# First units of two projections left unfinished for their last four steps, other PSUM banks for them, and tail pieces two chunks later

**Trace summary.** One profiled execution on the slowest core, in us unless ns is written; L12 is line 12 of the kernel. 1 busy time (PEld: TensorE's weight loads), 2 busy tenths in 40 slices (PEclk: granted clock), 3 DMA queues, 4 the chain that ended last, 5 costly groups with the idle time before them and its releaser, 6 DMA issues.

```text
span 2711.8 us, 37389 instructions; the slowest of 8 cores (2703.2 to 2711.8 us)
## 1 busy us (share of the span) xinstructions
PE 2609.6 (96%) x13153; PEld 1291.0 (48%) x13384; DVE 1223.8 (45%) x1849; ACT 596.3 (22%) x843; POOL 346.7 (13%) x755
## 2 busy tenths in 40 slices
PE   6999999997999999999999999999999999999995
PEld 5544444445444455444554445444464444644442
DVE  5315554335246444364443635346362553616523
ACT  6542210003321024200241013310133101430001
POOL 2101111111011101110111100011010110101101
PEclk9999999998999999999999999999999999999997
DMA  7986769942435542555335552354523545244430
GB/s 187 201 222 182 194 154 190 204 105 71 148 109 171 171 145 97 163 167 186 113 101 172 171 194 94 109 187 155 194 86 125 173 154 192 80 140 159 152 101 31
DMA packets 110313, 403.57 MB, mean 149 GB/s; under 512 B 12724, under 2 KB 12724, under 8 KB 108084
## 3 DMA queue, kind: packets, MB, share of 16 engines
q1 hardware_dynamic: 97316, 360.79, 40.3%
q0 software_dynamic: 12816, 40.38, 9.6%
HBM read 382.25 MB, written 58.72 MB: 163 GB/s over the span
## 4 chain that ended last, share of the span: by engine, by line
PE 88%; DVE 3%; issue 2%; DMA 2%; ACT 2%; POOL 1%; another core or an unknown queue 0%; DVEq 0%; ACTq 0%; POOLq 0%; SPq 0%
PE ps L506 16%; PE ps L493 16%; PE ps L480 15%; PE ps L519 15%; PE ps L531 8%; PE ps L391 7%; PE ps L465 6%; PE ps L440 4%; DMA wr<-s_w 2%; DVE xs L667 1%; PE ps L420 1%; ACT xs L1046 1%; PE ps L445 0%; DVE xs L670 0%; DVE h L687 0%
## 5 line engine op out<-in xcount | busy, mean ns | idle before, releaser
L480 PE MATMUL ps<-act,wr 128*128 128x512 bf16 x2001 | 449.0, 379 | 14.8 <-ACT act L1051 8.3
L519 PE MATMUL ps<-act,wr 128*128 128x512 bf16 x1735 | 394.9, 379 | 7.8 <-POOL act L1217 4.0
L506 PE MATMUL ps<-act,wr 128*128 128x512 bf16 x1506 | 346.5, 380 | 3.8 <-DMA wr<-s_w 2.2
L493 PE MATMUL ps<-act,wr 128*128 128x512 bf16 x1506 | 345.6, 379 | 1.6
L480 PEld LDWEIGHTS ps<-act,wr 128*128 128x128 bf16 x2048 | 199.3, 98 | 250.1 <-issue 17.1
L787 DVE TENSOR_TENSOR db<-ps,act 128x512 f32<-128x512 f32 x128 | 88.5, 691 | 425.3 <-PE ps L506 425.3
L519 PEld LDWEIGHTS ps<-act,wr 128*128 128x128 bf16 x1792 | 174.1, 98 | 213.6 <-issue 7.8
L465 PE MATMUL ps<-xnT,wr 128*128 128x258 bf16 x2048 | 241.2, 277 | 3.6 <-ACT xnT L999 1.3
L506 PEld LDWEIGHTS ps<-act,wr 128*128 128x128 bf16 x1536 | 150.5, 98 | 185.0 <-issue 4.9
L493 PEld LDWEIGHTS ps<-act,wr 128*128 128x128 bf16 x1536 | 150.2, 98 | 180.7
L531 PE MATMUL ps<-xnT,wr 128*128 128x512 bf16 x1024 | 232.8, 380 | 0.0
(11 more groups left out here) (106 smaller groups left out, 2231.2 us busy)
## 6 DMA issues: line engine op xcount, KB each, us to landing
wr<-s_w SPq DMA_DIRECT2D x480, 512.0 KB, 3.3
s_w<-wr SPq DMA_DIRECT2D x80, 512.0 KB, 8.8
wr<-wst POOLq DMA_DIRECT2D x64, 512.0 KB, 10.1
h<-x SPq DMA_DIRECT2D x32, 512.0 KB, 4.7
o<-h SPq DMA_DIRECT2D x32, 512.0 KB, 5.1
h<-wst SPq DMA_DIRECT2D x11, 1024.0 KB, 8.5
x<-x SPq DMA_DIRECT2D x22, 512.0 KB, 4.8
ffs<-wst SPq DMA_DIRECT2D x5, 1024.0 KB, 8.4
```

What stands on the lines that cost most here:

```text
L480: i = e.matmul(bank(dt_bank(it, m)), wt(n, k), mt(ud[it], k), start=(k == 0), stop=(k == 15))
L493: i = e.matmul(bank(A_BANK[j % 3]), wt(n, k), mt(dl[it], k), start=(k == 0), stop=(k == 15))
L506: i = e.matmul(bank(B_BANK[j % 3]), wt(n, k), mt(dl[it], k), start=(k == 0), stop=(k == 15))
L519: i = e.matmul(bank(A_BANK[c_ring(it, m)]), wt(n, k), mt(xh[it], k), start=(k == 0), stop=(k == 15))
```

**Timings so far.**

- time, median of 3 runs: 2711.35 us (2711.31 to 3226.19)
- the profiled execution's own time: 2713.34 us
- its span, slowest core (core 2): 2711.8 us (all cores: 2703.2 to 2711.8)
- mean granted TensorE clock, core 2: 0.991
- TensorE (PE) busy: 2609.6 us, 96%
- VectorE (DVE) busy: 1223.8 us, 45%
- ScalarE (ACT) busy: 596.3 us, 22%
- GpSimd (POOL) busy: 346.7 us, 13%
- DMA: mean 149 GB/s

**Task.**

```python
# x: (16, 2048, 1024); every projection below is a matmul
n = layernorm(x)
u, z = split(n @ W_in.T)                       # 2048 channels each
u = silu(conv3(u) + conv_b)                    # depthwise, along the sequence
delta = softplus(u @ W_dt.T)                   # DT
dA = exp(delta @ (-exp(A_proj)).T)             # A
dBu = (delta @ B_proj.T) * u                   # B
xs[t] = dA[t] * xs[t-1] + dBu[t]               # scan
ds[t] = ds[t-1] + u[t] * xs[t]                 # scan, starts at 1
y = (xs @ C_proj) * z * ds                     # C and Z
x = x + layernorm(y @ W_out.T)                 # WO
x = x + layernorm(layernorm(x) @ W_ffn[idx] + b[idx])   # FF, one expert of 8
```

**Change tried.** In every phase after the first, the first two DT units run as: unit 0 steps 0 to 11, unit 1 steps 0 to 11, unit 0 steps 12 to 15, unit 1 steps 12 to 15. The first C unit of every phase (of block 1 in phase 0) runs steps 0 to 11, then the first Z unit (both blocks' in phase 0), then its steps 12 to 15. From block 3 on, DT units 0 and 1 take banks 0 and 1, which WO used, and the later units go round banks 2 to 5. The tail's transposes come before DT units 2, 5, 8, 11 and not 1, 4, 7, 10, and its FF tiles after DT units 3, 6, 9, 12 and not 1, 4, 7, 10; ScalarE's part of them moves accordingly.

```diff
@@ -127,6 +127,9 @@
 
 
 def dt_bank(it, m):
+    if it > 2:
+
+        return m if m < 2 else (m - 2) % 4 + 2
     return ([2, 3, 4, 5] if it < 2 else [4, 5, 2, 3])[local(it, m) % 4]
 
 
@@ -429,7 +432,7 @@
                 if it == 1 and g == 0:
                     e.wait_ge(v_h, 2 * 6)
                 elif 2 <= it < NIT - 1 and g == 0:
-                    e.wait_ge(v_h, 2 * (4 * it + 4))
+                    e.wait_ge(a_dt, 2 * unit(it + 1, 1) + 2)
                 if g >= 1:
                     e.wait_ge(a_ff, 2 * c)
                 if c == 0:
@@ -466,20 +469,25 @@
                                      xt[:, k, s, :], start=(k == 0), stop=(k == 7))
                 i.then_inc(pe_u, 1)
 
-            def dt_unit(it, m, n):
+            def dt_unit(it, m, n, k0=0, k1=16):
                 j = local(it, m)
-                if j >= 4:
+                if k0 == 0 and j >= (4 if it < 3 else 6):
                     e.wait_ge(a_dt, 2 * (unit(it, m) - 4) + 2)
-                elif it < 2:
+                elif k0 == 0 and it < 2:
                     e.wait_ge(v_conv, 62 if j < 2 else 64)
-                else:
+                elif k0 == 0 and it == 2:
                     e.wait_ge(v_conv, 32 * it + (28 if j < 2 else 32))
-                for k in range(16):
+                elif k0 == 0 and j < 2:
+                    e.wait_ge(v_h, 2 * 4 * it)
+                elif k0 == 0:
+                    e.wait_ge(v_conv, 32 * it + 32)
+                for k in range(k0, k1):
                     if m == 0:
                         e.wait_ge(a_u, 16 * it + k + 1)
                     i = e.matmul(bank(dt_bank(it, m)), wt(n, k), mt(ud[it], k),
                                  start=(k == 0), stop=(k == 15))
-                i.then_inc(pe_dt, 1)
+                if k1 == 16:
+                    i.then_inc(pe_dt, 1)
 
             def a_unit(it, m, n):
                 j = local(it, m)
@@ -507,18 +515,19 @@
                                  start=(k == 0), stop=(k == 15))
                 i.then_inc(pe_b, 1)
 
-            def c_unit(it, m, n):
+            def c_unit(it, m, n, k0=0, k1=16):
                 j, u = local(it, m), unit(it, m)
-                if j < 3:
+                if k0 == 0 and j < 3:
                     e.wait_ge(v_xs, 2 * (base(max(0, it - 1)) + (29 if it < 2 else 13) + j) + 2)
-                else:
+                elif k0 == 0:
                     e.wait_ge(v_y, u - 2)
-                for k in range(16):
+                for k in range(k0, k1):
                     if m == 0:
                         e.wait_ge(g_xh, unit(it, k) + 1)
                     i = e.matmul(bank(A_BANK[c_ring(it, m)]), wt(n, k), mt(xh[it], k),
                                  start=(k == 0), stop=(k == 15))
-                i.then_inc(pe_c, 1)
+                if k1 == 16:
+                    i.then_inc(pe_c, 1)
 
             def z_unit(it, m, n):
                 j, u = local(it, m), unit(it, m)
@@ -571,7 +580,7 @@
                     if ph == 1:
                         if m == 1:
                             h_tile(0, 3)
-                        if m == 2:
+                        if m == 3:
                             ff_tile(0, 3)
                         if m == 4:
                             wo_tile(1, 0)
@@ -587,13 +596,22 @@
                             h_tile(1, 1)
                         if m == 15:
                             ff_tile(1, 1)
-                    if ph > 1 and m in (1, 4, 7, 10):
+                    if ph > 1 and m in (2, 5, 8, 11):
                         h_tile(it - 1, m // 3)
-                    wait_weights(e, n0 + 8 + m)
-                    for b in its:
-                        dt_unit(b, m, n0 + 8 + m)
-                    if ph > 1 and m in (1, 4, 7, 10):
-                        ff_tile(it - 1, m // 3)
+                    if ph > 0 and m == 0:
+
+                        wait_weights(e, n0 + 8)
+                        dt_unit(it, 0, n0 + 8, 0, 12)
+                        wait_weights(e, n0 + 9)
+                        dt_unit(it, 1, n0 + 9, 0, 12)
+                        dt_unit(it, 0, n0 + 8, 12, 16)
+                        dt_unit(it, 1, n0 + 9, 12, 16)
+                    elif ph == 0 or m > 1:
+                        wait_weights(e, n0 + 8 + m)
+                        for b in its:
+                            dt_unit(b, m, n0 + 8 + m)
+                    if ph > 1 and m in (3, 6, 9, 12):
+                        ff_tile(it - 1, m // 3 - 1)
 
                 for m in range(16):
                     n = n0 + 24 + 2 * m
@@ -612,11 +630,14 @@
                     n = n0 + 56 + 3 * p
                     wait_weights(e, n)
                     for b in its:
-                        c_unit(b, 2 * p, n)
+                        c_unit(b, 2 * p, n, 0, 12 if p == 0 and b == it else 16)
                     wait_weights(e, n + 1)
                     for m in (2 * p, 2 * p + 1):
                         for b in its:
                             z_unit(b, m, n + 1)
+                        if m == 0:
+
+                            c_unit(it, 0, n, 12, 16)
                     wait_weights(e, n + 2)
                     for b in its:
                         c_unit(b, 2 * p + 1, n + 2)
@@ -1115,10 +1136,10 @@
                             ff_norm(1, 0)
                         if m == 13:
                             h_norm(1, 2)
-                    if ph > 1 and m in (1, 4, 7, 10):
-                        ff_norm(it - 1, m // 3)
-                    if ph > 1 and m in (2, 5):
-                        h_norm(it - 1, 2 + m // 3)
+                    if ph > 1 and m in (3, 6, 9, 12):
+                        ff_norm(it - 1, m // 3 - 1)
+                    if ph > 1 and m in (4, 7):
+                        h_norm(it - 1, 1 + m // 3)
 
                 for m in range(16):
                     for b in blocks(ph):
```

**Effect.** Change in run time: -0.72%.

The kernel after took 2694.09 us (median of 5 runs, lowest 2690.36 us), the kernel before 2711.78 us (median of 5 runs, lowest 2711.31 us). The ratio is 0.9928, with a 95% interval of 0.9906 to 0.9951: 0.7% faster, and inside 2%. In the profiled executions the eight cores' spans were 2703.2 to 2711.8 us before and 2683.8 to 2692.5 us after; their mean fell from 2707.1 to 2688.5 us, by 18.6 us.

What follows compares the result with a forecast made beforehand. TensorE, busy 96% of the span, was taken to bound the kernel. Waits of 16.7 us less 1.3 us gave 15.4 us, some 10% might come back, and 2711.35 - 14 gave about 2697 us, range 2691 to 2708 us.

Steps and rivals of the forecast that it cites:

- TensorE bounds the kernel, and the change can only win back its idle time: Whole kernel: TensorE is busy for 96% of the span, other engines 45% at most; no matmul is added or removed.
- The price of the waits, 16.7 - 1.3 = 15.4 us: TensorE's waits: 8.3 us for SiLU, 4.4 for a bank, 4.0 for GpSimd's copy; all go but 1.3 us.
- The wait of DT's first unit for the convolution to leave its bank, 4.4 - 1.3 = 3.1 us: DT's start: the 4.4 us bank wait goes from block 3 on; block 2 keeps its longest wait, 1.3 us.
- Steps 12 to 15 of both first units come late enough: DT's steps come 2.6 us later against a 1.1 us wait, C's 1.7 against 0.7; 8.3 and 4.0 us go.
- Some 10% comes back as short waits: On TensorE: some 10% of the 15.4 us gain may return as short waits elsewhere, leaving 14 us.
- The moved tail is worth nothing: Tail pieces in DT keep their distance from FF tile to FF tile and own none of the waits: given nothing.
- The way to a slower time, weight slots held longer: First DT and C units free slots up to 2.6 us later; weight waits could cost 31 us, ending near 2727.

**Why the prediction came out right, and where its steps were off.**

The forecast was 2697 us (2691 to 2708), the measured time 2694.09 us.

**TensorE bounds the kernel, and the change can only win back its idle time: right.** PE's busy time went from 2609.6 to 2605.2 us and the span from 2711.8 to 2692.5 us. The main cause of the faster time is that TensorE no longer stops in the first units of DT and of C: their last steps come after other work, when the chunks that they need are ready, or nearly so. The split of the first two DT units, with the tail moved out of its way, took away 11 waits for the last SiLU chunks and made the kernel 11.4 us faster (ratio 0.9958, 0.9943 to 0.9972). The split of C's first unit took away 6 waits for GpSimd's copy and alone gave 4.6 us (0.9983, 0.9972 to 0.9993).

**The price of the waits, 16.7 - 1.3 = 15.4 us: too small.** The forecast took the idle time as the list of waits has it (8.3 us for SiLU, 4.4 us for a bank, 4.0 us for GpSimd's copy, less 1.3 us that stays). A matmul's record lasts 0.379 us and steps follow every 0.216 us, so each wait costs 0.163 us more than is listed. In one phase, taking DT's two waits away shortened it by 1.90 us (0.43 + 1.14 listed, and two restarts), and taking C's away by 0.83 us (0.66 and one). The sum that fits is 8.4 + 11 x 0.163 = 10.2 us for SiLU, 4.0 + 6 x 0.163 = 5.0 us for C, 1.8 + 5 x 0.163 = 2.6 us for the bank: 17.8 us, where the mean of the cores' spans fell by 18.6 us in the profiled executions. Of the rest, 0.2 us and a restart were a wait of the last FF tile in phase 1 that went with the moved tail. In the executions of the kernel after that took 2691.65 and 2690.36 us the mean was lower still (2686.1 and 2685.6 us), so that up to 3.7 us of the gain lie outside the sum; where they come from stays open.

That 2697 us came within 3 us of the measured time is in part luck: the restarts that were left out (3.6 us) and the 10% that was taken off for new waits made the forecast gain too small, and the bank's row, too long by 1.3 us, made it too large.

**The wait of DT's first unit for the convolution to leave its bank, 4.4 - 1.3 = 3.1 us: over-priced, and treated as a part of its own.** The slowest core listed 4.4 us because the record of DT's first matmul was missing in its trace, and the gap was booked as idle; six other cores listed 2.9 to 3.2 us, of which the 1.1 us of block 2, which keeps its bank, stayed. With its restarts, 1.8 + 5 x 0.163 = 2.6 us was true. More important, new banks with whole units gained nothing (0.9999, 0.9990 to 1.0009): the SiLU row grew from 8.4 to 11.1 us as the bank row shrank. Only with the SiLU wait gone is the bank worth 0.52 us a phase, by which a phase was longer when the old banks were put back into the whole change.

**Steps 12 to 15 of both first units come late enough: right for C, and for DT by a margin that the forecast did not see.** It compared the 2.6 us by which DT's steps were moved with the longest wait, 1.1 us. But once no step waits, unit 0 runs ahead by all its waits together: 0.43 + 1.14 us and two restarts make 1.90 us, and without the bank wait it starts 0.52 us earlier. That is 2.42 us of the 2.6 us. In one of the five phases VectorE's part of the convolution, and with it the last SiLU, came 0.36 us later, which was too late: the 32 steps of the first two units took 7.25 us, where the other phases have 7.07 us. The kernel after lists no wait for SiLU or for GpSimd's copy, as 0.163 us of such a delay are covered by the record before. C's steps were moved by 1.7 us against 0.66 us and a restart.

**Some 10% comes back as short waits: did not happen.** One whole phase of the kernel after, from 993 to 1318 us, has no listed wait of TensorE at all.

**The moved tail is worth nothing: right for it alone, and it hid a condition.** Alone it gave a ratio of 0.9996 (0.9986 to 1.0006) and no change of a phase's length (327.60 against 327.57 us). But with everything else changed and the tail left where it was, the kernel took as long as before (1.0006, 0.9995 to 1.0017). The first FF tile writes the banks that DT's first units now fill, and it then waited 2.66 us in each of five phases for ScalarE, whose first Exp lies behind a table load of 1.28 us. So the move pays nothing by itself, and with the new banks it is needed. Whether the split of DT's units with the old banks would need it as well was not run; the FF tile would then wait for VectorE's copy of the transpose, about 0.9 us and a restart by the trace of the kernel with the tail left in place, which is an estimate.

**The way to a slower time, weight slots held longer: not seen.** Waits for weights were 2.8 + 1.3 us after on the slowest core and 2.2 + 0.8 us before, the eight cores scatter from 1.1 to 4.9 us after and from 1.8 to 3.9 us before, and none of these waits is at DT.

**What to carry to other kernels.**

When a first unit must wait for the last chunks that another engine makes, leave its last steps until another unit has run its early ones; the steps of other work between must last as long as all waits of the first unit together, each with its restart, and as long as whatever lets that unit start earlier: here 1.90 + 0.52 = 2.42 us, or 11.2 steps of 0.216 us, of the 12 that were there. Price a wait as its listed idle time plus the part of a matmul's record that overlaps the next step, and look for missing records where two cores list it differently. Of waits that stand one behind another on the same chain, the early one is worth nothing until the late one is gone; and whoever takes a bank from a neighbour must move the neighbour away from the drain of that bank.

**What the runs showed that was not expected.**

- Idle time in the view of waits is 0.163 us short for each restart of TensorE (0.379 less 0.216 us). Over the 22 waits that went, this is 3.6 us, a fifth of the gain. TensorE's busy time holds the same 3.6 us before: on the cores with all records it fell from 2619.8 to 2615.9 us in the mean, though not one matmul went.
- With the tail left where it was, ScalarE's table load of 1.28 us between SiLU and Exp started when the first DT unit's result was there, 0.77 us after ScalarE had fallen idle. In the kernel after TensorE does not wait for it; with the FF tile right behind DT's first units it lay on the way to the end of a 2.66 us wait.
- One weight load takes far longer than the median, at nearly the same place before and after: the chain has it from 2153.09 us for 25.89 us before and from 2138.16 us for 26.60 us after, where the median load landed 3.3 and 3.4 us after its issue. It makes the one wait of B for weights (2.2 and 2.8 us). Why it is slow stays open.
